# Sixteen gathers of a chunk issued between two layers of a graph network

**Profile.** How to read it: one execution, slowest core, us unless ns; L and a number is a source line. 1 busy time by engine, 2 the same in 40 slices (tenths; PEclk the granted TensorE clock), 3 DMA queues, 4 the chain that set the end, 5 groups by cost and what they waited for, 6 DMA issues and landing times.

```text
span 2177.8 us, 46027 instructions
## 1 busy us (share of the span) xinstructions
PE 1816.4 (83%) x10541; PEld 1246.1 (57%) x10696; DVE 1439.2 (66%) x5312; ACT 672.6 (31%) x1260; POOL 1579.0 (73%) x1664
## 2 busy tenths in 40 slices
PE   5699999888888888888867888888889888888887
PEld 4366666656555556555634555555656555555555
DVE  6478777776776766766634666666657667666665
ACT  2455454443433434434211122212212222122221
POOL 7777777777777777777267777777777777777771
PEclk9899999898999999999878899999998989999998
DMA  9889898888888888888456667676767676676661
GB/s 308 258 268 289 270 290 277 263 257 252 264 257 248 264 257 255 258 257 248 150 158 190 195 200 203 193 207 190 201 202 202 197 202 199 202 203 193 203 196 38
DMA packets 352070, 487.96 MB, mean 224 GB/s; under 512 B 115187, under 2 KB 217890, under 8 KB 351932
## 3 DMA queue, kind: packets, MB, share of 16 engines
q1 hardware_dynamic: 236515, 248.47, 37.6%
q0 software_dynamic: 78416, 212.84, 33.7%
q10 hardware_dynamic: 37017, 25.40, 3.9%
HBM read 407.69 MB, written 81.38 MB: 225 GB/s over the span
## 4 chain that ended last, share of the span: by engine, by line
POOL 56%; issue 19%; PE 15%; DMA 4%; DVE 3%; ACTq 1%; POOLq 1%; ACT 0%; DVEq 0%; SPq 0%
POOL xsrc L539 56%; PE bSC L834 4%; PE pair L845 4%; PE pair L797 3%; PE pair L814 2%; DMA proj<-xsrc 1%; DMA xsrc<-x_table,idx_slot 1%; DMA xsrc<-h_table,idx_slot 1%; ACTq L574 1%; PE pair L800 1%; PE pair L818 1%; PE bX L899 0%; POOLq L534 0%; PE bXT L879 0%; PE bXT L789 0%
## 5 line engine op out<-in xcount | busy, mean ns | idle before, releaser
L539 POOL DMA_INDIRECT xsrc<-h_table,idx_slot x824 | 785.0, 953 | 296.4 <-issue 249.0
L539 POOL DMA_INDIRECT xsrc<-x_table,idx_slot x767 | 728.7, 950 | 235.9 <-issue 228.8
L648 ACT ACTIVATE zc<-pair 128x512 f32<-128x512 f32 x416 | 248.5, 597 | 1335.6 <-PE pair L818 762.5
L797 PE MATMUL pair<-edge_in,wts 128*128 128x512 f32 x832 | 485.2, 666 | 18.8 <-DMA window<-proj 18.6
L814 PEld LDWEIGHTS pair<-ident,xsrc 128*128 128x128 f32 x1600 | 198.6, 151 | 515.5 <-DMA xsrc<-h_table,idx_slot 265.3
L834 PE MATMUL bSC<-fT,attn_at 128*32 128x128 f32 x3328 | 478.3, 291 | 16.6 <-issue 2.1
L1253 DVE TENSOR_TENSOR fT<-pair,zc 128x512 f32<-128x512 f32 x416 | 285.5, 686 | 306.2 <-ACT zc L648 303.3
L814 PE MATMUL pair<-ident,xsrc 128*128 128x128 f32 x1600 | 276.7, 300 | 222.9 <-DMA xsrc<-h_table,idx_slot 143.7
L845 PEld LDWEIGHTS pair<-amat,xsrc 128*128 128x128 f32 x3328 | 424.4, 197 | 62.5 <-issue 49.4
L845 PE MATMUL pair<-amat,xsrc 128*128 128x42 f32 x3328 | 456.6, 289 | 2.5 <-DVE amat L1137 2.3
L834 PEld LDWEIGHTS bSC<-fT,attn_at 128*32 128x32 f32 x3328 | 349.8, 116 | 111.9 <-issue 92.6
(11 more groups left out here) (152 smaller groups left out, 1313.5 us busy)
## 6 DMA issues: line engine op xcount, KB each, us to landing
edge_in<-eT SPq DMA_DIRECT2D x208, 256.0 KB
rel_bc<-relrow_g SPq DMA_DIRECT2D x416, 128.0 KB
h1T<-h SPq DMA_DIRECT2D x208, 256.0 KB
edge_in<-h1T SPq DMA_DIRECT2D x208, 256.0 KB
stage<-h_table ACTq DMA_DIRECT2D x896, 1.0 KB
window<-proj SPq DMA_DIRECT2D x416, 32.0 KB
xsrc<-h_table,idx_slot POOLq DMA_INDIRECT x824
xsrc<-x_table,idx_slot POOLq DMA_INDIRECT x767
```

The costliest lines, as they stand in the source:

```text
L539: pool.indirect_dma_start(xsrc[b][:, i, 0:width], None, table, bass.IndirectOffsetOnAxis(ap=idx_slot[b][:, i:i + 1], axis=0)).then_inc(L.g ...
L648: nc.scalar.mul(zc[s][:, :], bZ[s][:, :], SLOPE).then_inc(L.z_scaled, 1)
L797: mm(bZ[s][:, :], fij, edge_in[q][:, :], start=True, stop=False)
```

**Timings so far.**

- median of 3 runs: 2175.28 us (2172.75 to 2178.43)
- the profiled execution's own time: 2179.63 us
- its span, first to last instruction: 2177.8 us
- mean granted TensorE clock, as a share of 2.4 GHz: 0.927
- busy: PE, DVE, POOL, ACT: 1816.4, 1439.2, 1579.0, 672.6 us
- first and last gather of layer 2 start at: 1097.16 and 2131.97 us

**Computes.**

```
f = (x @ W_ni.T)[src] + (x @ W_nj.T)[dst] + e @ W_fij.T
f = leaky_relu(f, 0.2)
a = softmax of (f @ attn) over the edges with the same dst
h = segment_sum((x @ W_node.T)[src] * a, dst)
```

**Patch.** Sixteen tiles of layer 2's third chunk (`SPEC`; buffer `xsrc[2]`, groups 0 to 3 of the chunk, groups 16 to 19 of the layer) leave POOL's row in layer 2 and are gathered before it. Ten of them (`FAR`) are gathered from rows below 5752, once slabs 0 to 23 are stored, six from rows below 5994, once slab 24 is. Indices at or above the bound are left out by the gather. What is left out is filled in: VectorE makes one-hots of the tile's indices against the nodes of slabs 24 and 25 (`make_near`), TensorE multiplies them with these rows, which are still on chip (`near_products`: four products of 128x256 for the first ten tiles, two for the other six), and VectorE copies the product under a mask into the gathered tile (`fill_missing`). For that slab 24 is copied to the tile `h1_0`, and the one-hots take turns in `h1_1` to `h1_3`. The 16 rows of indices are broadcast over the partitions into the last eight tiles of `xsrc[2]`, so POOL's gathers for those eight tiles wait until all 16 one-hots are made. Products 0 and 1 and their one-hots come ahead of layer 2's first group; each of the next fourteen slots takes one more. In TensorE's groups 16 to 19 the wait is for `fixed` in place of the gather.

```diff
+EARLY = CH - 2
+READY = EARLY * 2 * NB - LEAD
+SPEC = 16
+FAR = 10
+LATER = (EARLY + 1) * 2 * NB - LEAD
+NEAR_AT = range(1, SPEC - 1)
...
+        near_idx = flat2[:, (TC - SPEC // 2) * 2 * P:TC * 2 * P].bitcast(i32)
+        near_rows = h1[0][:, :].rearrange("p (b d) -> p b d", b=2)
+        near = [h1[1 + u % 3][:, :].rearrange("p (h e) -> p h e", h=4) for u in range(SPEC)]
...
+        near_bank = [(bX2, bXT)[u % 2][:, 0:2 * P] for u in range(SPEC)]
...
+                if L.n == 1:
+                    sp.wait_ge(L.z_made, EARLY * GC)
+                    sp.dma_start(idx_slot[XB - 1][:, :], idxC[XB - 1, :, :]).then_inc(idx_in[XB - 1], 16)
                 if narrow:
                     slab_load(L, CH - 2)
                 if L.n == 1:
                     sp.wait_ge(L.z_made, NG)
-                    for c in range(XB):
+                    for c in range(XB - 1):
...
                         load_edges(L2, n, n, narrow)
+                    sp.wait_ge(L.num_made, EARLY * GC)
+                    sp.dma_start(near_idx[:, :], idxE[0:1, :].partition_broadcast(P)).then_inc(near_idx_in, 16)
                 if narrow:
                     slab_load(L, CH - 1)
...
                     for g in range(GC):
+                        if L.n == 2 and isinstance(c, int) and c == XB - 1:
+                            if g < SPEC // TG:
+                                continue
+                            if g * TG == TC - SPEC // 2:
+                                pool.wait_ge(near_made, SPEC)
...
+            def gather_early():
+                b = XB - 1
+                pool.wait_ge(idx_in[b], (L2.uses_before[b] + 1) * 16)
+                pool.wait_ge(L1.num_made, EARLY * GC)
+                pool.wait_ge(L1.slab_stored, 16 * EARLY)
+                for i in range(SPEC):
+                    ready = READY if i < FAR else LATER
+                    if i == FAR:
+                        pool.wait_ge(L1.slab_stored, 16 * (EARLY + 1))
+                    pool.indirect_dma_start(
+                        xsrc[b][:, i, :], None, h0_table[0:ready, :],
+                        bass.IndirectOffsetOnAxis(ap=idx_slot[b][:, i:i + 1], axis=0),
+                        bounds_check=ready - 1, oob_is_err=False).then_inc(early_in, 16)
+
             layer(L1)
+            gather_early()
             pool.wait_ge(L1.slab_stored, 16 * CH)
             layer(L2)
...
+                rows = slab_tile(k)
+                if isinstance(k, int) and k == CH - 2:
+                    act.wait_ge(L.h1_stored[0], 16 * (NG // GS))
...
+                        if L.n == 2 and isinstance(c, int) and c == XB - 1 and g < SPEC // TG:
+                            pe.wait_ge(fixed, (g + 1) * TG)
+                        elif L.n == 2 and b == AID_AT % XB and g == GC - 1:
...
+                def near_products(u):
+                    pe.wait_ge(near_made, u + 1)
+                    if u == 0:
+                        pe.wait_ge(L1.ni_copied, CH)
+                        pe.wait_ge(L1.rows_copied, CH)
+                        pe.wait_ge(L1.low, CH)
+                    if u == 1:
+                        pe.wait_ge(L1.h_made, CH)
+                    if u >= 2:
+                        pe.wait_ge(fixed, u - 1)
+                    first = 0 if u < FAR else 2
+                    for h in range(first, 4):
+                        nb = slab_at(CH - 2 + h // 2)[1]
+                        rows = (near_rows, nrows)[h // 2]
+                        last = mm(near_bank[u], near[u][0:nb, h, :], rows[0:nb, h % 2, :],
+                                  start=h == first, stop=h == 3)
+                    last.then_inc(fix_made, 1)
...
+                        if L.n == 2 and isinstance(c, int) and n == 0:
+                            near_products(0)
+                            near_products(1)
                         if front:
                             z_sum(c, g, b, rounds)
...
+                        if L.n == 2 and isinstance(c, int) and n in NEAR_AT:
+                            near_products(n + 1)
...
+            for h in range(4):
+                at, nb = slab_at(CH - 2 + h // 2)
+                v.tensor_scalar(node_of[:, h:h + 1], iota_col[:, :], float(at + h % 2 * nb), None, ALU.add
+                                ).then_inc(node_made, 1)
...
+                def make_near(u):
+                    first = 0 if u < FAR else 2
+                    shape = (P, 4 - first, P)
+                    if u >= 3:
+                        dve.wait_ge(fix_made, u - 2)
+                    v.tensor_tensor(near[u][:, first:4, :], near_idx[:, u * P:(u + 1) * P].unsqueeze(1).broadcast_to(shape),
+                                    node_of[:, first:4].unsqueeze(2).broadcast_to(shape), ALU.is_equal
+                                    ).then_inc(near_made, 1)
+
+                def fill_missing(u):
+                    if u == 0:
+                        dve.wait_ge(early_in, 16 * SPEC)
+                        dve.wait_ge(missing_made, 2)
+                    dve.wait_ge(fix_made, u + 1)
+                    v.copy_predicated(xsrc[XB - 1][:, u, :], missing[:, u:u + 1].broadcast_to((P, 2 * P)),
+                                      near_bank[u]).then_inc(fixed, 1)
...
                         if not one and front and not (static and n == NG - 1):
                             one_hot(c, g + 1)
+                        if not one and static and n in NEAR_AT:
+                            make_near(n + 1)
+                        if not one and static and n == 0:
+                            make_near(0)
+                            make_near(1)
...
+                        if not one and static and n == 1:
+                            fill_missing(0)
+                        if not one and static and n - 1 in range(SPEC - 1):
+                            fill_missing(n)
...
                 dve.wait_ge(num_zero, L.n)
+                if not one:
+                    find_missing()
```

More of the change, by code:

```diff
@@ L130, in above, with program @@
         eng.wait_ge(sem, value)
-def program(nc, eT, xT, xrows, idxC, idxR, dstT, dstC, dst8, ends, w_fij1, w_ni1, w_nj1, w_node1, attn1,
+def program(nc, eT, xT, xrows, idxC, idxR, idxE, dstT, dstC, dst8, ends, w_fij1, w_ni1, w_nj1, w_node1, attn1,
             w_fij2, w_ni2, w_nj2, w_node2, attn2, out):
@@ L488, in layer @@
                     slab_load(L, 0)
-                    with sp.Fori(1, CH - 1) as k:
+                    with sp.Fori(1, CH - 2) as k:
                         slab_load(L, k)
+                    slab_load(L, CH - 2)
                     slab_load(L, CH - 1)
@@ L585, in _, with slab_tile @@
             act.dma_start(proj[1][N:NP, :], proj[0][N:NP, :]).then_inc(pad_copied, 16)
+            def slab_tile(k):
+                return near_rows if isinstance(k, int) and k == CH - 2 else nrows
             def slab_copies(L, k):
@@ L742, in layer @@
                     whole_slab(0)
-                    with act.Fori(1, CH - 1) as k:
+                    with act.Fori(1, CH - 2) as k:
                         whole_slab(k)
+                    whole_slab(CH - 2)
                 whole_slab(CH - 1)
@@ L956, in layer @@
                     slab_rest(0)
-                    with pe.Fori(1, CH - 1) as k:
+                    with pe.Fori(1, CH - 2) as k:
                         slab_sum(k, NG)
                         slab_rest(k)
+                    slab_sum(CH - 2, NG)
+                    slab_rest(CH - 2)
                 slab_sum(CH - 1, NG)
@@ L1215, in slab_low, with find_missing @@
                                     ).then_inc(L.low, 1)
+                def find_missing():
+                    b = XB - 1
+                    dve.wait_ge(idx_in[b], (L2.uses_before[b] + 1) * 16)
+                    v.tensor_scalar(missing[:, 0:FAR], idx_slot[b][:, 0:FAR], float(READY), None, ALU.is_ge
+                                    ).then_inc(missing_made, 1)
+                    v.tensor_scalar(missing[:, FAR:SPEC], idx_slot[b][:, FAR:SPEC], float(LATER), None, ALU.is_ge
+                                    ).then_inc(missing_made, 1)
+                    dve.wait_ge(node_made, 4)
+                    dve.wait_ge(near_idx_in, 16)
+                    for q in range(1, GS):
+                        dve.wait_ge(L1.h1_stored[q], 16 * (NG // GS))
+                def make_near(u):
[13 more added lines that the diff above has]
+                                      near_bank[u]).then_inc(fixed, 1)
                 def turn(c, front, soft):
-                    fixed = isinstance(c, int)
-                    due = lambda n: not fixed or 0 <= n < NG
+                    static = isinstance(c, int)
+                    due = lambda n: not static or 0 <= n < NG
                     begin = c * GC - LAG - 1
-                    if fixed and not due(begin):
+                    if static and not due(begin):
                         skip = min(GC, max(0, -begin))
@@ L1232, in turn @@
                         n, s, q = c * GC + g, g % 2, g % GS
```

(11 more changed lines are left out.)

61 lines of the change are left out of this document (36 added, 25 removed).

**Forecast.** POOL's back-to-back row of 824 gathers was taken to set layer 2's length, with 45.55 us idle before it. Terms -20.1 and +0.5 gave -19.6, so 2160.0 profiled, 2155.7 against the median; range 2151 to 2166.

**Effect.** The kernel now needs 0.78% less time.

The changed kernel takes **2160.01 us** (median of 6 runs, 2156.88 to 2162.27) against 2178.06 (2172.75 to 2178.43, 6 runs) for the kernel before on the same chip: a ratio of 0.9922 [0.9909, 0.9935], or 17 us less on 2175.28 (the two medians are 18 us apart). The profiled execution took 2158.1 us, its span 2156.2, its granted clock 0.940 of 2.4 GHz. The page after, in the order of the earlier trace rows: busy time, the chain by engine, the costliest POOL group.

A forecast was written before the change was run, and what follows sets the result against it.

The forecast's parts named there:

- The likeliest case: Whole kernel: the forecast of 2155.7 us holds, with its own range of 2151 to 2160; chance 0.73.
- three signs of being wrong: Changed trace: POOL waits on DVE in the third chunk, an early gather exceeds 1.5 us, or layer 2's gathers lengthen.
- The sixteen gathers, 20.1 us off the row: POOL, layer 2: sixteen gathers of 1.257 us leave the row of 824 and fit into the idle stretch before it.
- The start of the row, +0.5 (up to 2): POOL, layer 2's first gather: slab 25's store landing beside early gathers costs 0.5 us, up to 2.
- two runs split by a wait near 1086: POOL, before layer 2: ten early gathers end near 1086.5, then a wait for slab 24, then six more.
- Two SBUF operands on DVE, taken as none (0 to 5.3): POOL's gathers beside DVE's sixteen new compares: 0.33 us each, 5.3 us at most, taken as none.
- the rival's price of 9.4 us: POOL, layer 2: DVE holds it up for each compare's whole length, 9.4 us, giving 2165.1; chance 0.04.
- TensorE to slot 14: Third chunk: sixteenth near one-hot near 1180, POOL needs it at 1187.59, no cost; rival of lateness, slower than before, 0.05.
- some 9 us late: TensorE, start of layer 2: a sign expected in the changed trace, its first group some 9 us late.
- Afterwards: Layer 2 after group 19: TensorE at 4.2 us a slot against POOL's 5.03 catches up in some 18 slots; tail unchanged.
- SP, slab 24 in another tile: Before layer 2: index broadcast of 5.7 us done before 1079, and ACT's copy of slab 24; nothing waits, no cost.
- Half the gain: Layer 2: rival that TensorE becomes the bound and the gain stops short, at some 2168 us; chance 0.03.

The follow-up runs named there:

- experiment 1: Changed kernel with the sixteen early gathers made to wait for all slabs, so no longer in POOL's idle gap: 2181.09 us, ratio 1.0011 to the kernel before.
- no_repair: Changed kernel without near one-hots, products, masks and fill-ins, early gathers and broadcast kept: 2160.26 us, ratio 0.9909 to the kernel before.
- bcast_later: Changed kernel with SP's index broadcast issued after the slab load instead of ahead of it: 2161.34 us, ratio 0.992 to the kernel before.
- best: Changed kernel with the broadcast after the slab load and node numbers in PSUM for all but the last compare: 2157.74 us, ratio 0.9922; repeated 2160.52, 0.9934.
- experiment 2: Changed kernel without the filling-in (2160.26 us), or with compares of tiles 0 to 11 made three times (2157.71 us); gathers beside compares read from the traces.

**Why the prediction was right.**

The forecast was 2155.7 within 2151 to 2166, 0.88 for faster; it came to 2160.01, or by the ratio 0.9922 on 2175.28 to 2158.3. The likeliest case happened: the forecast's own range was 2151 to 2160, and 2160.01, at its edge, comes from a chip on which the kernel before took 2178.06 and not 2175.28. The sum took 19.6 us off, and about 17 came. Of its three signs of being wrong, the third came in part: the first hundred gathers of layer 2 lengthened by some 1.6 us in all. Point by point:

- **The sixteen gathers, 20.1 us off the row.** Right, and experiment 1 shows that the gap alone pays. The row is 1036.1 us in the mean of the two profiles before and 1017.3 in the three of after: 18.8. The missing 1.3 would fit the term below on DVE but doesn't show it: the two rows before differ by 2.5 us, and the row of `no_repair`, without the compares, is 1017.0 as well.
- **The start of the row, +0.5 (up to 2).** Mis-sized: 4.7 to 4.8 us after slab 25's store in all three profiles against 3.2 before, so +1.5, within the bound of 2. Two steps made it. The first early gather came 8.1 to 9.2 us after slab 23's store where the forecast had 5, beside the edge loads and the broadcast; moving the broadcast brings it to 5.1 in `bcast_later`, 5.3 and 6.6 in `best` and its repetition. And the bound costs 0.055 us a gather, which the prediction had between "below 1.25" and 2.5 and took as nothing. The "two runs split by a wait near 1086" did not come, for the same reason: slab 24 had landed before the first ten were through; in `bcast_later` the wait came (1.79 us before the eleventh).
- **Two SBUF operands on DVE, taken as none (0 to 5.3).** Mis-sized: 1.6 us. The reading of the one 1.28 us gather under such an op was half right. That op ends at 1158.60, and by the rule of experiment 2 (what was left, less 0.12) it explains 0.07 of the 0.33 us; the rest is the layer's one-hot behind it, which ends at 1158.86 and gives 0.33. And "7 us over the whole layer" hid that sixteen long compares next to a gather would be hit more often. The Trainium skill, "SBUF — State Buffer", section "Who interferes with whom", says that a DVE instruction with two SBUF inputs contends with a GpSimd one that reads SBUF, and one with at most one SBUF input (outside its two-port modes) does not. The runs agree for the compares: four or five gathers over 1.2 us with two such inputs; with one, none in `best`, and one in its repetition, which the layer's one-hot holds and not the compare. They agree with the exclusive lock in that section in so far as a held gather goes on when the compare ends; that a gather keeps the lock for its whole length they don't show, for the gather begun 0.08 us ahead of its compare (1153.16) was held, and no compare in the trace of after took over 0.69 us. What failed was the rival's price of 9.4 us, every compare in full: a compare of d us meets the sensitive moment of a gather in d of 1.25 cases and then holds it for d/2, which is 10 x 0.68 x 0.68 / 2.5 + 6 x 0.41 x 0.41 / 2.5 = 2.3 us. This is an estimate made afterwards from the rows above (1.5 with 0.12 taken off each compare), and is what the term should have been.
- **TensorE to slot 14.** Right, on the safe side. Product 0 took 3.57 us (forecast 3.44), product 1 2.15 (2.06), group 0 started 22.6 us after slab 25's store (1115.9 - 1093.76 = 22.1); that is 14.9 us later than before the change (1101.51 - 1093.76 = 7.75), so the "some 9 us late" among the signs holds for its f (1113.46, 9.3 later), not for its start. The slots with a product took 4.43 us (1117.96 to 1122.39) where 4.74 was summed, and the one-hot was done 14.6 us before POOL's need, not 8. Even so twice the products use it up, so the margin is real and not large.
- **Afterwards.** Slots 16 to 41 took (1292.37 - 1181.87) / 26 = 4.25 us (forecast 4.2), and gather waits were back at groups 40 to 42 (forecast slot 40). Last gather at 2111.08 (forecast near 2112), though with a layer 1 that was 5.3 us shorter, a later start and a longer row than summed: that agreement is partly luck.
- **SP, slab 24 in another tile.** Nothing waited: SP was free again at 1073.75 for slab 25's load, after the broadcast had landed (1062.44 + 8.4, where 5.7 was forecast); what the broadcast cost is in the start of the row above.
- **A slip among the rivals.** "Half the gain" with TensorE as the bound would be 2165.5, not 2168; nothing rests on it.

Sum with the measured terms: -20.1 + 1.3 (the compares, and what the row scatters) + 1.5 = -17.3, against the ratio's -17.0. That they agree to 0.3 us is luck, since the stretches outside the sum, layer 1 and the tail, each differ by about 6 us between profiles. Open: why they do, and what holds slab 25's store back in `best` and its repetition.

**What to carry to other kernels.**

Where an engine sets the length of a stage with back-to-back work and stands idle just before it, moving work into that gap pays most of its price (here 17 of 20 us) even if TensorE and VectorE must do extra work for it, as long as that extra work ends before the bound engine needs its result: find that point and count the spare microseconds. Then price what is new on the bound engine itself, here 0.055 us a bounded gather and 1.6 us for compares that meet its gathers, because there nothing hides it. A repair worth 1 to 3 us at one end of a stage can be seen in the rows of a trace, not in medians of runs that spread over up to 11.

**What the runs showed that was not expected.**

A bound on an indirect gather costs POOL 0.05 us (1.00 in place of 0.95 us) even when it excludes nothing. An indirect gather is held by some VectorE instructions (compares with both operands in SBUF, the layer's own one-hot) that run at a moment near its start, and then to the end of that instruction (1.22 to 1.31 us in place of 0.95); one begun 0.33 us before the compare isn't touched (0.94). From slab 25's store to the first gather that needs it 3.0 to 3.4 us passed without early gathers; where POOL waited for it behind them, 3.2 in `bcast_later`, but 4.7 and 6.0 in `best` and its repetition. And a broadcast of 1 MB took 8.4 us to land; with it in front, the first gather of slab 23's rows came 8.1 to 9.2 us after that slab's store, without it 5.1 to 6.6.
